# Graph attention kernel: q and k projected a step later, 14 mask seeds a step on ScalarE, transposed masks by DMA

### What is the reference?

```python
# x (8, 1024, 128) f32, adj (8, 1024, 1024) int32; H, E, DK = 4, 128, 32
Q = jnp.einsum('bnd,hde->bhne', x, Wq)
K = jnp.einsum('bnd,hde->bhne', x, Wk)
V = jnp.einsum('bnd,hde->bhne', x, Wv)
scores = jnp.where(adj[:, None] > 0, jnp.einsum('bhne,bhme->bhnm', Q, K) / np.sqrt(DK), -jnp.inf)
heads = jnp.einsum('bhnm,bhme->bhne', jax.nn.softmax(scores, axis=-1), V)
y = x + heads.transpose(0, 2, 1, 3).reshape(8, 1024, E) @ Wo.T + bo
out = (y - mean(y)) / sqrt(var(y) + 1e-5)      # over the last axis
```

### What was edited?

- The input `adj_cols`, its loads and ScalarE's `mask_cols` items go. SyncE issues four DMA transposes a step instead, each of one 128x1024 bf16 block of `mask` in SBUF into `mask_cols` in SBUF.
- Of the 32 tiles of a step VectorE seeds 5 (9 before), ScalarE 14 (none), TensorE 13 (23).
- q and k of the next graph are projected in the odd step, a step ahead of their stacks' loads, which become separate items by head; v stays in the even step. `TABLE` is rearranged and now says where the matmuls with values stand.
- VectorE takes one of the six adds of a step (key block 5) from GpSimd.
- Ahead of the first step the order is changed, GpSimd issues the loads of the first k stacks, ScalarE those of the q and k weights.
- In the last step the denominators' matmuls over the running sums are issued at its end, ahead of AFTER, the bias is added to the residual by GpSimd, and the rest goes by halves.

```diff
+    (0, ("cols", 1, 1)), (1, ("max", 1, 1, 0)), (2, ("cols", 1, 0)), (2, ("fill", "k", 1)), (2, ("mask", 1, 2)),
+    (2, ("max", 1, 1, 1)), (2, ("values", 6)), (3, ("max", 1, 1, 2)), (3, ("fill", "q", 1)), (4, ("add", 1)),
+    (4, ("fill", "k", 3)), (4, ("max", 1, 1, 3)), (5, ("values", 7)), (5, ("cols", 1, 2)), (5, ("mask", 1, 3)),
+    (6, ("max", 1, 2, 0)), (7, ("fill", "q", 0)), (7, ("q",)), (7, ("copy", "q")), (7, ("denoms",)), (7, ("drain",)),
+    (7, ("add", 2)), (8, ("low", "q")), (8, ("turn", "denoms")), (9, ("recip",)), (10, ("fill", "k", 0)),
+    (10, ("max", 1, 2, 1)), (10, ("divide",)), (10, ("fill", "q", 3)), (11, ("fill", "q", 2)), (11, ("values", 0)),
+    (11, ("max", 1, 2, 2)), (13, ("max", 1, 2, 3)), (15, ("max", 1, 3, 0)), (15, ("add", 3)), (16, ("max", 1, 3, 1)),
+    (17, ("values", 1)), (17, ("mask", 2, 0)), (18, ("max", 1, 3, 2)), (18, ("max", 1, 3, 3)), (20, ("norm", 2)),
+    (20, ("shift",)), (20, ("fill", "k", 2)), (20, ("values", 2)), (20, ("values", 3)), (21, ("max", 2, 0, 0)),
+    (22, ("project",)), (24, ("add", 5)), (25, ("v",)), (25, ("k",)), (25, ("cols", 1, 3)), (25, ("shift_row",)),
+    (25, ("mask", 2, 1)), (25, ("copy", "v")), (25, ("max", 2, 0, 1)), (25, ("add", 6)), (25, ("copy", "k")),
+    (26, ("add", 7)), (27, ("low", "k")), (28, ("stats",)), (28, ("values", 4)), (28, ("values", 5)),
+    (29, ("max", 2, 0, 2)), (31, ("pow",)), (31, ("max", 2, 0, 3)),
 ]
-BY_VECTOR = (3, 5, 8, 9, 12, 13, 16, 20, 21)
-
-
-def build_kernel(nc, x, x_cols, adj, adj_cols, wq, wk, wv, wo_t, bo, out):
+BY_VECTOR = (5, 8, 20, 22, 23)
+VECTOR_ADDS = (5,)
+BY_SCALAR = (3, 4, 6, 7, 9, 12, 13, 17, 18, 19, 21, 26, 29, 30)
...
-    JOBS = ("max", "q", "k", "v", "denoms", "project")
-    BEFORE = ([("adj",), ("weights",), ("adj_cols",), ("q",), ("mask", 1, 0), ("copy", "q"), ("k",), ("mask", 1, 1),
-               ("copy", "k"), ("low", "q"), ("low", "k"), ("mask", 1, 2), ("mask", 1, 3)]
-              + [("mask_cols", 1, i) for i in range(PAIRS)]
-              + [("max", 1, c, h) for h in range(H) for c in range(NB)]
-              + [("mask", 2, 0), ("shift",), ("shift_row",), ("max", 2, 0, 0), ("max", 2, 0, 1), ("v",), ("copy", "v")]
-              + [("max", 2, 0, 2), ("max", 2, 0, 3), ("mask", 2, 1)])
+    JOBS = ("max", "q", "k", "v", "sums", "denoms", "project")
+    BEFORE = ([("adj",), ("q",), ("mask", 1, 0), ("copy", "q"), ("k",), ("mask", 1, 1), ("copy", "k"), ("low", "q"),
+               ("low", "k"), ("weights",)]
+              + [("fill", which, h) for which in "qk" for h in range(H)]
+              + [("more_adj",), ("v",), ("copy", "v"), ("mask", 1, 2), ("mask", 1, 3)]
+              + [("max", 1, c + i, h) for c in (0, 2) for h in range(H) for i in range(2)]
+              + [("cols", 1, c) for c in range(NB)]
+              + [("mask", 2, 0), ("shift",), ("shift_row",), ("max", 2, 0, 0), ("max", 2, 0, 1), ("mask", 2, 1)])
+    FIRST = [(0, ("max", 1, 0, 2)), (1, ("max", 1, 0, 3)), (3, ("q",)), (3, ("copy", "q")), (3, ("low", "q")),
+             (6, ("k",)), (6, ("copy", "k")), (6, ("low", "k")), *((8 + h, ("fill", which, h)) for h in range(H) for which in "qk")]
     AFTER = ([("denoms",), ("turn", "denoms"), ("values", LAST, MT - 1), ("recip",), ("drain",), ("norm", 2)]
-             + [("divide", c) for c in range(NB)] + [("project",), ("pow",), ("norm", 1)])
+             + [("divide", c) for c in range(NB)] + [("project",), ("stats",), ("pow",), ("norm", 1)])
...
-            if kind in ("q", "k", "v") or arg in ("q", "k", "v"):
+            if kind in ("q", "k") or kind in ("copy", "low") and arg in ("q", "k"):
+                wanted = s % 2 == 1 and s < STEPS - 3
+            elif kind == "fill":
+                wanted = s % 2 == 0 and 0 < s < STEPS - 2
+            elif kind == "v" or arg == "v":
                 wanted = s % 2 == 0 and s < STEPS - 2
             elif kind in ("max", "mask"):
                 wanted = s + arg < STEPS
...
+                if item[0] == "more_adj":
+                    for c in range(2):
+                        sp.wait_ge(masks_made, c + 1)
+                        sp.dma_start(adj_in[:, c, :], adj_blocks[c + 2]).then_inc(adj_loaded[c], 16)
+                if item[0] == "cols":
+                    to, c = s + item[1], item[2]
+                    sp.wait_ge(masks_made, NB * to + c + 1)
+                    if to >= 2:
+                        sp.wait_ge(scores_ready, (to - 1) * TILES)
+                    sp.dma_start_transpose(mask_cols[:, to % 2, :, c * P:c * P + P], mask[:, c, :]
+                                           ).then_inc(cols_turned[c], 16)
...
+                if item[:2] == ("fill", "k") and s == -1:
+                    fill_stack(pool, s, *item[1:])
+                if item[0] == "add" and s < LAST and item[1] not in VECTOR_ADDS:
                     add_group(pool, nc.gpsimd, s, item[1])
                 if item == ("divide",):
...
+                    pool.wait_ge(res_loaded, 16 * STEPS)
+                    pool.wait_ge(weights_loaded, 48)
+                    nc.gpsimd.tensor_tensor(x_res[:], x_res[:], bo_sb[:].unsqueeze(1).broadcast_to([P, NB, E]), ALU.add
+                                            ).then_inc(res_biased, 1)
...
-                        pe.wait_ge(mask_cols_made, PAIRS * (s + 1))
+                        cols_full(pe, s)
...
                     if t in BY_VECTOR:
 
                         pe.wait_ge(seeded, s * len(BY_VECTOR) + sorted(BY_VECTOR).index(t) + 1)
+                    elif t in BY_SCALAR:
+                        pe.wait_ge(seeded_by_act, s * len(BY_SCALAR) + sorted(BY_SCALAR).index(t) + 1)
...
-                elif kind == "denoms":
+                elif kind in ("sums", "denoms"):
                     pe.wait_ge(fills, FILLS)
-                    if s == STEPS:
-                        pe.wait_ge(sums_added, s * ADDS - 1)
+                    summands = [prob_sums[:, 0], prob_sums[:, 1]]
+                    if kind == "sums":
+                        pe.wait_ge(sums_added[0], STEPS * ADDS)
+                        pe.wait_ge(sums_added[1], STEPS * ADDS - 1)
+                    elif s == STEPS:
                         pe.wait_ge(probs_ready, s * TILES)
-                        summands = [prob_sums[:, 0], prob_sums[:, 1], probs[:, (MT - 1) % RING]]
+                        summands = [probs[:, (MT - 1) % RING]]
                     else:
-                        pe.wait_ge(sums_added, s * ADDS)
-                        summands = [prob_sums[:, 0], prob_sums[:, 1]]
-                    for h in range(H):
-                        for i, summand in enumerate(summands):
+                        pe.wait_ge(sums_added[0], s * ADDS)
+                        pe.wait_ge(sums_added[1], s * ADDS)
+                    for i, summand in enumerate(summands):
+                        for h in range(H):
                             last = nc.tensor.matmul(job[slot][DK * h:DK * h + DK, 0:HALF], ones[:], summand[:, h, :],
-                                                    start=(i == 0), stop=(i == len(summands) - 1))
+                                                    start=(i == 0 and s < STEPS), stop=(i == len(summands) - 1 and kind != "sums"))
+                    if kind == "sums":
+                        return
...
+                    if t + 2 in BY_SCALAR:
+                        if t + 2 == min(BY_SCALAR):
+                            cols_full(act, s)
+                        if s * TILES + t > 0:
+                            act.wait_ge(probs_ready, s * TILES + t)
+                        nc.scalar.mul(scores[(s * TILES + t + 2) % 3][:], mask_cols[:, s % 2, (t + 2) // H, :], -1.0
+                                      ).then_inc(seeded_by_act, 1)
...
-                if kind == "mask_cols":
-                    to, i = s + item[1], item[2]
-                    act.wait_ge(adj_cols_loaded[i % 2], 32 * to + 16 * (i // 2 + 1))
-                    act.wait_ge(fills, FILLS)
-                    if to >= 2:
-                        act.wait_ge(probs_ready, (to - 2) * TILES + (2 * i + 2) * H)
-                    nc.scalar.activation(mask_cols[:, to % 2, 2 * i:2 * i + 2, :], adj_cols_in[:, i % 2], ACT.Relu,
-                                         scale=-MASKED, bias=masked[:]).then_inc(mask_cols_made, 1)
...
-                if kind == "add" and s == LAST:
+                if kind == "add" and (s == LAST or item[1] in VECTOR_ADDS):
                     add_group(dve, nc.vector, s, item[1])
...
+                        if s == STEPS and c % 2 == 0:
+                            if c == 0:
+                                dve.wait_ge(half_projected, 1)
+                            else:
+                                dve.wait_ge(job_full[slot], uses(n) + 1)
+                            dve.wait_ge(res_biased, 1)
+                            half = job[slot][:, c // 2 * HALF:c // 2 * HALF + 2 * E].rearrange("p (c e) -> p c e", c=2)
```

(108 more changed lines are left out.)

47 lines of the change are left out of this document (19 added, 28 removed).

### What did one profiled run look like?

How to read it: one execution, slowest core, us unless ns; L and a number is a source line. 1 busy time by engine, 2 the same in 40 slices (tenths; PEclk the granted TensorE clock), 3 DMA queues, 4 the chain that set the end, 5 groups by cost and what they waited for, 6 DMA issues and landing times.

```text
span 621.7 us, 9620 instructions
## 1 busy us (share of the span) xinstructions
PE 584.8 (94%) x3000; PEld 278.2 (45%) x3000; DVE 495.9 (80%) x909; ACT 462.4 (74%) x761; POOL 463.0 (74%) x161
## 2 busy tenths in 40 slices
PE   4499999999999999999999999999999999999793
PEld 1235444445454554455454554455454554543231
DVE  1497788988888798988988798978888798985653
ACT  3226787877888888878888788878888788887352
POOL 4000887978797988978897898978897898989310
PEclk9558999999999999999999999999999999999787
DMA  8955874578637964577737964577737964311011
GB/s 272 233 192 180 220 204 141 174 186 206 223 95 244 220 200 142 187 202 190 233 99 233 225 201 147 176 209 185 247 89 232 227 200 153 105 55 36 0 35 34
DMA packets 61314, 106.21 MB, mean 171 GB/s; under 512 B 9424, under 2 KB 26448, under 8 KB 61264
## 3 DMA queue, kind: packets, MB, share of 16 engines
q1 hardware_dynamic: 60688, 104.03, 57.6%
q10 hardware_dynamic: 576, 1.57, 1.2%
HBM read 75.96 MB, written 4.46 MB: 129 GB/s over the span
## 4 chain that ended last, share of the span: by engine, by line
PE 83%; POOL 5%; DVE 2%; issue 2%; ACT 1%; ACTq 0%; POOLq 0%; DVEq 0%
PE scores L387 19%; PE job L412 19%; PE heads_acc L397 18%; PE scores L386 13%; PE job L438 6%; POOL prob_sums L271 4%; PE job L418 4%; PE job L425 3%; PE job L446 2%; DVE masked_scores L551 1%; ACT y_norm L521 0%; DVE prob_sums L271 0%; DVE scores L542 0%; DVE q_lo L566 0%; POOL rstd L356 0%
## 5 line engine op out<-in xcount | busy, mean ns | idle before, releaser
L468 ACT ACTIVATE probs<-scores 128x512 f32<-128x512 f32 x512 | 281.8, 598 | 93.3 <-PE scores L387 89.8
L551 DVE CUSTOM_DVE_ANT_0 masked_scores<-job,mask 128x1024 bf16<-128x1024 f32 x256 | 305.4, 1221 | 46.6 <-PE job L412 45.0
L271 POOL TENSOR_TENSOR prob_sums<-prob_sums,probs 128x2048 f32<-128x2048 f32 x60 | 275.3, 4588 | 7.4 <-ACT probs L468 1.6
L387 PE MATMUL scores<-q_stack,k_stack 97*128 97x512 f32 x512 | 251.9, 546 | 2.8 <-DVE scores L542 2.1
L271 POOL TENSOR_TENSOR prob_sums<-probs 128x2048 f32<-128x2048 f32 x30 | 137.4, 4579 | 111.0 <-ACT probs L468 72.9
L412 PE MATMUL job<-k_stack,q_stack 96*128 96x512 f32 x512 | 179.1, 436 | 14.6 <-DMA k_stack<-k_lo 10.8
L386 PE MATMUL scores<-mask_cols,minus_ident 128*128 128x512 bf16 x368 | 144.4, 392 | 0.5 <-issue 0.3
L412 PEld LDWEIGHTS job<-k_stack,q_stack 96*128 96x128 f32 x512 | 93.0, 199 | 85.8 <-issue 47.7
L397 PE MATMUL heads_acc<-probs,values 128*32 128x512 f32 x1024 | 126.3, 604 | 0.0
L387 PEld LDWEIGHTS scores<-q_stack,k_stack 97*128 97x128 f32 x512 | 100.1, 198 | 48.7 <-ACT probs L468 35.4
L542 DVE TENSOR_SCALAR scores<-mask_cols 128x512 f32<-128x512 bf16 x144 | 97.7, 691 | 29.0 <-ACT probs L468 27.9
(11 more groups left out here) (41 smaller groups left out, 272.7 us busy)
## 6 DMA issues: line engine op xcount, KB each, us to landing
adj_in<-adj SPq DMA_DIRECT2D x64, 512.0 KB, 4.7
adj_cols_in<-adj_cols SPq DMA_DIRECT2D x64, 512.0 KB, 4.6
q_stack<-q_hi SPq DMA_DIRECT2D x64, 128.0 KB, 2.4
k_stack<-k_hi SPq DMA_DIRECT2D x56, 128.0 KB, 3.5
x_t<-x_cols SPq DMA_DIRECT2D x8, 512.0 KB, 6.1
q_stack<-q_lo SPq DMA_DIRECT2D x32, 128.0 KB, 2.4
x_res<-x SPq DMA_DIRECT2D x16, 256.0 KB, 5.7
out<-y_norm SPq DMA_DIRECT2D x16, 256.0 KB, 3.2
```

Source lines behind the costliest of these rows:

```text
L271: ops.tensor_tensor(prob_sums[:, i].rearrange("p h n -> p (h n)"), before.rearrange("p h n -> p (h n)"), probs[:, g % RING].rearrange("p h ...
L387: nc.tensor.matmul(bank[:], k_stack[par][:, h, mt * P:mt * P + P], q_stack[par][:, half, h, :], start=False, stop=True, skip_group_check=t ...
L468: nc.scalar.activation(probs[:, (t // H) % RING, t % H, :], scores[(s * TILES + t) % 3][:], ACT.Exp, scale=SCALE).then_inc(probs_ready, 1)
L551: nc.vector.tensor_tensor_reduce(out=masked_scores[:, slot, :], in0=job[slot][:], in1=mask[:, c, :], scale=1.0, scalar=LOWEST, op0=ALU.sub ...
```

### How long did it take before?

| | |
|---|---|
| Median of three runs | 620.69 us (620.6 to 621.62) |
| Profiled execution: time, span | 623.67 us, 621.7 us |
| Mean granted TensorE clock | 0.956 |
| Busy in the span: PE, DVE, ACT, POOL | 584.8, 495.9, 462.4, 463.0 us |
| Chain that ended last, by engine | PE 83%, POOL 5%, DVE 2%, issue 2%, ACT 1% |
| Mask seeds by TensorE, L386 | 368, 144.4 us busy |
| Mask seeds by VectorE, L542 | 144, mean 691 ns |
| Adds of probabilities, L271 | GpSimd 90, 4,527 to 4,621 ns; VectorE 5 (last step only), 2,249 to 2,293 ns |
| Row masks L498, transposed masks L507, by ScalarE | 64 of mean 1150 ns, 64 of mean 1153 ns |
| Loads of `adj_cols` | 64 of 512 KB, median 4.6 us from issue to landing |

### What happened to the run time?

The changed kernel takes 582.84 us (median, 582.16 to 585.52) against 620.64 us for the kernel before, measured beside it: a ratio of 0.94 with a 95% interval of 0.9365 to 0.9435. The profiled execution's span is 580.6 us, 41.1 us shorter than the 621.7 us of before, at a mean granted clock of 0.962. The medians differ by 37.8 us: the profiled execution of the kernel before, at 623.67 us, was itself 3.0 us above its median.

What follows compares the result with a forecast made beforehand. TensorE was taken to set the pace before the change, TensorE and ScalarE balanced after it. From 620.7 us, 17 for the steps, 6 for the start and 4 for the end leave 593.7; predicted 594 us, range 576 to 612 us.

Steps and rivals of the forecast that it cites:

- TensorE is the bound, and mask matmuls at 0.23 us are what leaves it: Mid-kernel steps: TensorE sets the pace at 34.7 us a step; ten mask matmuls leaving take 2.3 us off each step.
- TensorE's forecast of 32.4 us a step: Mid-kernel steps: what TensorE needs for a step once ten mask matmuls are gone, about 32.4 us.
- A step of 33.6 us, 17 us saved: All 16 steps: TensorE and ScalarE balanced within 0.2 us, each waiting for the other; 1.1 us saved a step, about 17 us.
- mutual waiting: In each step: TensorE and ScalarE, nearly equal in work, wait for each other in order, making the step 33.6 us.
- ScalarE's term: Each step: 28.8 us, less 4.6 for four mask_cols activations, plus 8.4 for fourteen seeds at 0.60 us, is 32.6 us.
- The rival, ScalarE becoming the bound in its in-order queue and 632 us: Steps: seeds cost ScalarE 0.69 us each, so it needs 33.9 us, 36 with waits; about 632 us; chance of slower 0.13.
- The transposes late by as much: Steps: the other way to about 632 us, DMA transposes arriving late enough to cost as much; chance of slower 0.13.
- The start, 6 us for the DMA queues: Before the first step: DMA is short, share 1.03 from 10 to 20 us; adj_cols loads leave, saving 6 us after transposes' latency.
- The end, 4 us: Kernel's end: most of 3.95 us of denominator matmuls in the chain done earlier, and the halved norm helps; 4 us saved.

### Why was the prediction right in its sign and range and too small in its middle?

The main cause of the outcome: TensorE was busy 100% of the middle at the full granted clock and set the pace, and the change takes ten mask matmuls of each step off it. With ten seeds a step given back to TensorE in the changed kernel, and nothing else altered, the 16 steps take 545.6 us in place of 517.4 us: 28.2 of the 33.0 us that the steps gained, and of the 41.1 us by which the profiled span fell from 621.7 to 580.6 us. Start (3.9 us) and end (4.2 us) give 8.1 us. The last 4.8 us are a balance within the steps, read from the traces and not tried by itself. Against the kernel before, the one with the seeds given back takes 7.8 us more for the first two steps, which hold one more projection of q and k and two max jobs that stood ahead of them. It takes 7.8 us less for the next twelve, which hold one projection fewer, and 4.8 us less for the last two (60.2 and 64.9 us), where the kernel before ran from 575 to 600 us at a granted clock of about 0.8. The profiled execution of the kernel before was also 3.0 us above its median.

- **TensorE is the bound, and mask matmuls at 0.23 us are what leaves it: right.** 160 of them predict 37 us; the steps gained 33.0 us in all, and the run with the seeds given back puts 0.176 us on each. In the middle two steps in a row took 65.2 us, 32.6 us each (34.8 us before), so TensorE's forecast of 32.4 us a step held. The seeds' full length did not come through; part of it came back at the score matmuls: in 300 to 378 us their share of the chain rose from 23.7% for 72 of them to 27.0% for 76, 0.257 to 0.277 us each. That they wait for ScalarE there is a reading of the waits: over the span the weight loads of the score matmuls waited 67.7 us for exponentials, and 28.9 us with the ten seeds given back.
- **A step of 33.6 us, 17 us saved: the step that failed, in size.** The prediction let ScalarE come out as long as TensorE (32.6 and 32.4 us a step) and put 1.0 us of mutual waiting on top. Measured were 32.6 us a step in the middle and 517.4 / 16 = 32.3 us on average (34.4 before), with TensorE busy all through the middle: of the mutual waiting hardly any came. ScalarE's term was too big: fourteen seeds at 0.60 us were to cost it 8.4 us. Its busy time rose from 462.4 to 501.4 us while the 73.7 us of `mask_cols` left, which makes 112.7 us for 224 seeds: 0.50 us a seed or 7.0 us a step, though one lasts 0.618 us, since neighbours overlap. ScalarE then needs 96% of the middle, some 31 us of a step, and a margin of about 1 us is left, where the prediction saw none. ScalarE in the changed kernel, a seed between exponentials:

```profile
312.01 0.64 ACT L534 ACTIVATE scores<-mask_cols 128x512 f32<-128x512 bf16 x1
312.53 0.63 ACT L526 ACTIVATE probs<-scores 128x512 f32<-128x512 f32 x1
313.01 0.65 ACT L534 ACTIVATE scores<-mask_cols 128x512 f32<-128x512 bf16 x1
```

  The exponential starts 0.12 us before the end of the seed, and 0.618 - 0.12 is the 0.50 us. The Trainium skill's page "ScalarE: Activation LUTs", in "What ACT_TABLE_LOAD costs", says that back-to-back ACTIVATEs overlap by about 93 ns; the trace agrees in kind, at 0.12 us. Against the kernel with ten seeds given back a seed comes out cheaper still, 501.4 - 435.3 = 66.1 us for 160, 0.41 us each. There the exponentials wait 178 times for their scores, in the changed kernel 46 times; where a wait closes, one more overlap of 0.12 us arises, 16 us in all by an estimate from these counts, which is the difference.
- **The rival, ScalarE becoming the bound in its in-order queue and 632 us: it did not happen, but the runs show how near it was.** Three more seeds a step on ScalarE gave 619.81 us, 37 us back. Putting the matmuls with values back in their old places, with all seeds as changed, gave 630.16 us, 47 us back. And moving ten seeds to ScalarE in the kernel before, order and `mask_cols` untouched, gave 699.39 us. So the gain hangs on where the other work stands in the list, which the prediction left out: it took the rearranged `TABLE` as free of cost and of merit.
- **The transposes late by as much: did not happen.** The 64 DMA transposes landed in a median of 3.6 us, at most 6.1 us, and the longest wait that they ended was one of 6.6 us, of ScalarE. The Trainium skill's page "Advanced Engine Details and Errata", in "X-Bar Transpose (TRN2)", has it that transposing DMAs are as fast as regular ones; here 256 KB took 3.6 us transposed and the plain loads of 512 KB a median of 3.8 us, so the time to landing is alike, and for the bytes moved the trace does not show them as equal.
- **The start, 6 us for the DMA queues: right within 2 us, by luck and for the wrong reason.** The DMA share from 10 to 20 us fell from 1.03 to 0.57, but from 20 to 40 us it was 0.94 and 0.98 (1.04 and 0.74 before), and the first max job only came from 22.25 to 20.28 us, and the transposition of the maxima from 44.8 to 44.2 us. The 3.9 us come behind that, where v and two max jobs of the second step stood ahead of the first score: with the first projection of v alone put back behind the maxima the first score came 0.9 us later, and the two jobs fill 2.1 us of the timeline of before. It is no net gain, as those two jobs moved into step 0; the first two steps, which now also hold a second projection of q and k, grew from 67.3 to 71.5 us.
- **The end, 4 us: right in size, in part by another way.** 4.2 us were measured. The prediction had most of the denominators' matmuls done earlier, and they were not: all 24 still stand behind the last score matmul (2.66 us in the chain). They got shorter: the denominators and the last values take 6.3 us of TensorE before (603.8 to 610.1 us) and 3.6 us after (566.9 to 570.6 us) for the same matmuls. What follows them, with the norm by halves, went from 11.6 to 10.0 us. The denominators' order changed with the split: before, three matmuls in a row summed into the same 32 output partitions; after, the four heads in turn take four different slices. The Trainium skill's page "TensorE: Matmul & The Clock Gate", in "Why this matters for your kernels", says that narrow matmuls into distinct 32-partition slices run side by side, 2.38 times as fast for three; the trace shows the gain at this place, and none for the denominators in the middle, where 16 took 1.87 us before and 1.85 us after. That the order is the cause was not tried by itself.

Open is how the 78 us by which moving ten seeds alone slowed the kernel before split between the old order, ScalarE's `mask_cols` and the granted clock (a mean of 0.930 there, 0.956 before; at most 21 us by an estimate from the time at the lower level).

### What carries over to other kernels?

Work moved off a full engine was worth three quarters of its length (28 of 37 us here) as long as the engine that takes it keeps a little slack; ask how far that slack goes, for here three items more per step lost 37 us at once. Where two in-order engines feed each other through three buffers, the place of the other work in their queues is worth as much as the work itself: the same instructions with seven items moved by one to six tiles took 47 us longer. Price an added ScalarE instruction by what it adds to busy time (0.41 to 0.50 us here), not by its own length (0.62 us). And when a change moves work from one stretch to another, compare the stretch that received it as well: 3.9 us saved ahead of the first step here stand beside first steps that are 4.2 us longer.

### What did the runs show of the hardware?

- ScalarE's neighbouring activations overlap by some 0.12 us in the rows shown, so 14 seeds and 32 exponentials of 0.6 us each fit a 32.3 us step with the rest of its work.
- A transposing DMA of a 128x1024 bf16 block from SBUF to SBUF lands in 3.6 us beside other traffic; the packets under 512 B rose from 9,424 to 75,984, with no loss of time that the trace shows.
